# Two more looked-up features in a recommendation tower, and its looks, layers and gathers in another order

**Profile.** One profiled execution on the slowest core, in us unless ns is written; L12 is line 12 of the kernel. 1 busy time (PEld: TensorE's weight loads), 2 busy tenths in 40 slices (PEclk: granted clock), 3 DMA queues, 4 the chain that ended last, 5 costly groups with the idle time before them and its releaser, 6 DMA issues.

```text
span 531.3 us, 6733 instructions
## 1 busy us (share of the span) xinstructions
PE 427.3 (80%) x2320; PEld 342.9 (65%) x2320; DVE 296.0 (56%) x718; ACT 214.9 (40%) x480; POOL 295.2 (56%) x248
## 2 busy tenths in 40 slices
PE   0999779488888199998989179997998999989727
PEld 0776578367777177776687076876677675587616
DVE  2999769458677176485587044849197222322200
ACT  1334455426344252644342154635324544453302
POOL 6888308668676637585737407667674745550000
PEclk9999999979989699998999669999999999979958
DMA  8787684546548714582468711567274312420310
GB/s 205 201 230 207 164 216 128 133 107 161 154 117 198 177 34 107 133 208 64 113 170 199 164 29 45 133 158 179 55 185 100 87 36 49 110 73 1 80 27 1
DMA packets 40324, 65.60 MB, mean 123 GB/s; under 512 B 20489, under 2 KB 23177, under 8 KB 40292
## 3 DMA queue, kind: packets, MB, share of 16 engines
q1 hardware_dynamic: 32612, 49.45, 36.3%
q0 software_dynamic: 7680, 15.74, 12.6%
HBM read 56.63 MB, written 8.53 MB: 123 GB/s over the span
## 4 chain that ended last, share of the span: by engine, by line
PE 49%; DVE 14%; DMA 10%; SPq 8%; POOL 7%; ACT 7%; issue 5%; DVEq 0%; ACTq 0%
PE short_bank L523 16%; PE long_bank L413 13%; PE long_bank L436 11%; DVE one_hot L685 10%; POOL rows L376 7%; DMA whole_table<-in_tbl 7%; SPq L333 5%; PE short_bank L483 4%; PE long_bank L452 4%; DVE low_table L662 4%; ACT combined L569 3%; DMA scratch<-dots 2%; SPq L319 1%; DMA rows<-in_tbl,all_ids 1%; PE long_bank L467 1%
## 5 line engine op out<-in xcount | busy, mean ns | idle before, releaser
L376 POOL DMA_INDIRECT rows<-in_tbl,all_ids x240 | 294.3, 1226 | 178.7 <-PE short_bank L523 76.9
L685 DVE TENSOR_SCALAR one_hot<-spread_ids,chunk_row 128x512 fp32r<-128x512 int32 x368 | 151.0, 479 | 67.2 <-PE long_bank L413 65.6
L523 PE MATMUL short_bank<-combined 128*128 128x108 f32 x1024 | 130.1, 290 | 48.6 <-ACT combined L575 15.6
L413 PE MATMUL long_bank<-one_hot,high_table 125*128 125x512 f32 x368 | 148.1, 402 | 25.1 <-DVE one_hot L685 20.9
L523 PEld LDWEIGHTS short_bank<-combined 128*128 128x128 f32 x1024 | 127.6, 206 | 53.0 <-issue 36.2
L413 PE MATMUL long_bank<-one_hot,low_table 125*128 125x512 f32 x368 | 145.3, 395 | 0.0
L713 DVE COPY dots<-short_bank 32x108 f32<-32x108 f32 x256 | 69.6, 272 | 82.6 <-PE short_bank L523 71.3
L413 PEld LDWEIGHTS long_bank<-one_hot,high_table 125*128 125x128 f32 x368 | 70.4, 191 | 45.4 <-issue 28.3
L585 ACT COPY dots<-short_bank 32x108 f32<-32x108 f32 x256 | 61.2, 239 | 48.5 <-PE short_bank L523 45.5
L413 PEld LDWEIGHTS long_bank<-one_hot,low_table 125*128 125x128 f32 x368 | 70.4, 191 | 14.0
L547 ACT CAST high_table<-whole_table 125x1024 fp32r<-125x1024 f32 (+1 forms) x44 | 48.2, 1096 | 61.3 <-DMA whole_table<-in_tbl 61.3
(11 more groups left out here) (20 smaller groups left out, 101.5 us busy)
## 6 DMA issues: line engine op xcount, KB each, us to landing
whole_table<-in_tbl SPq DMA_DIRECT2D x36, 448.0 KB
spread_ids<-in_ids_by_feature SPq DMA_DIRECT2D x44, 256.0 KB, 4.7
scratch<-dots SPq DMA_DIRECT2D x32, 208.0 KB, 3.0
whole_table<-in_tbl SPq DMA_DIRECT2D x8, 560.0 KB
rows<-in_tbl,all_ids POOLq DMA_INDIRECT x240, 2.9
pairs<-scratch SPq DMA_DIRECT2D x96, 29.2 KB
whole_table<-in_tbl SPq DMA_DIRECT2D x36, 52.0 KB
scratch<-dots SPq DMA_DIRECT2D x32, 52.0 KB, 3.1
```

The source lines that it names most:

```text
L376: nc.gpsimd.indirect_dma_start(rows[:, t % 2, slot, :], None, tables[f][:, :], bass.IndirectOffsetOnAxis(ap=all_ids[:, t, slot - 1:slot], ...
L413: last = nc.tensor.matmul(long_use(job), table_parts[part][0:ROWS_K, s % TABLE_PLACES, c, :], one_hot[0:ROWS_K, (chunks_before(s) + c) % H ...
L523: last = nc.tensor.matmul(short_use(t, N_GROUPS + b)[:, q * SQUARE:(q + 1) * SQUARE], combined[:, t % 2, samples, :].rearrange("d j v -> d ...
L685: last = nc.vector.tensor_scalar(to, of, row, None, ALU.is_equal)
```

**Timings so far.**

| what | value |
|---|---|
| median of 3 runs | 539.11 us (535.05 to 539.77) |
| profiled execution | 532.93 us |
| its span in the trace | 531.3 us |
| TensorE (PE) busy | 427.3 us, 80% |
| VectorE (DVE) busy | 296.0 us, 56% |
| ScalarE (ACT) busy | 214.9 us, 40% |
| GpSimd (POOL) busy | 295.2 us, 56% |
| mean granted TensorE clock | 0.937 |
| moved by DMA | 65.60 MB, mean 123 GB/s |

**Computes.**

```python
e = jnp.stack([tbl_0[ids[:, 0]], ..., tbl_25[ids[:, 25]]], axis=1)
combined = jnp.concatenate([dense_features[:, None, :], sparse_features], axis=1)
interactions = jnp.einsum('bfd,bgd->bfg', combined, combined)
interactions_flat = interactions[:, _IU0, _IU1]
z = jnp.concatenate([dense_features, interactions_flat], axis=1)
h = jnp.concatenate([z, r_dense_features], axis=1)
h = jnp.maximum(h @ W_top1 + b_top1, 0.0)
h = jnp.maximum(h @ W_top2 + b_top2, 0.0)
y = h @ W_top3
```

**Change tried.** Features 4 and 8 (tables of 1250 rows) are looked up too, so 13 features are gathered and 13 looked up. One-hot places go from 15 to 20. A block's layers 1 and 2 now follow the dots of the next block's tile 0, and the looks follow those of tiles 1 to 3. The transposes of tile t+1 come in one piece after one step of the long work, and the gathers of tile t+2 always wait for them. The looked-up vectors of a block have one place instead of two halves, one of which was double. The moves for a block's tile 0 come in three pieces. The dots of a block are stored to scratch and loaded back once per block (per half in the last), with the loads of pairs spread among those of tables, and half of the last half's traffic is issued by ScalarE.

```diff
-LOOKED_UP = {0: 1250, 2: 1250, 1: 1000, 5: 1000, 7: 1000, 9: 1000, 17: 1000, 20: 1000, 22: 1000, 24: 1000, 25: 1000}
+LOOKED_UP = {0: 1250, 1: 1000, 5: 1000, 7: 1000, 2: 1250, 4: 1250, 8: 1250, 9: 1000, 17: 1000, 20: 1000, 22: 1000, 24: 1000,
+             25: 1000}
...
-HOT_PLACES = 15
+HOT_PLACES = 20
-SPLIT_AHEAD = 3
+SPLIT_AHEAD = 2
...
-LOOKS_AFTER = [range(0, 2), range(2, 5), range(5, 8), range(8, N_LOOK)]
-
-MOVED_TWICE = (0, PER_BLOCK)
-LATE_LOOK = 8
-
-LEAD = [12, 12, 12, 5]
+LOOKS_AFTER = [range(0), range(0, 4), range(4, 8), range(8, N_LOOK)]
+
+FIRST_MOVES = [(0, 8), (8, 11), (11, N_LOOK)]
+
+STEPS_BEFORE_TURN = 1
+
+LEAD = [HOT_PLACES, 10, 10, 10]
...
-    third = outs(m - 2, THIRD) if m > 1 else []
-    return [third + outs(m - 1, [0, 1]) + look(m + 1, LOOKS_AFTER[0]),
-            outs(m - 1, [2]) + look(m + 1, LOOKS_AFTER[1]),
-            outs(m - 1, [3, 4]) + look(m + 1, LOOKS_AFTER[2]),
-            look(m + 1, LOOKS_AFTER[3]) + outs(m - 1, [5])][u]
+    looks = look(m + 1, LOOKS_AFTER[u])
+    if m == 0 or u > 1:
+        return looks
+    return outs(m - 1, range(5)) if u == 0 else outs(m - 1, [5]) + looks[:1] + outs(m - 1, THIRD) + looks[1:]
...
-        first_looked_up = sb("first_looked_up", [P, N_LOOK, HALF_COLS])
-        last_looked_up = sb("last_looked_up", [P, 2, N_LOOK, HALF_COLS])
+        looked_up = sb("looked_up", [P, N_LOOK, COLS])
...
+                wait_for_dots(v)
+                if v < LAST:
+                    store(v, range(IN_QUAD))
+                    for s in looks[:2]:
+                        load_ahead(s)
+                    wait_for_scratch(v)
+
+                    per_look = -(-len(PAIR_LOADS) // len(looks[1:]))
+                    for i, s in enumerate(looks[1:]):
+                        if i > 0:
+                            load_ahead(s)
+                        load(v, PAIR_LOADS[i * per_look:(i + 1) * per_look])
...
+                else:
+
+                    store(v, range(IN_QUAD // 2))
+                    wait_for_scratch(v)
+                    load(v, PAIR_LOADS[0::2])
...
-                if layer_steps(t):
-
-                    pool.wait_ge(dots_done, (t + 1) * FILLS)
-                else:
-
-                    pool.wait_ge(turned_done, (t + 2) * N_GROUPS)
+
+                pool.wait_ge(turned_done, (t + 2) * N_GROUPS)
                 gather(t + 2)
...
-                for kind, of, i in JOBS[t]:
-                    if kind == "look":
-                        look_up(of, i)
-                    elif i in THIRD:
-                        layer3(of)
-                    else:
-                        for _ in layer1(of, i) if i in FIRST else layer2(of, i - LAYER1):
-                            for _ in range(turns_per_step):
-                                next(turns, None)
-                for _ in turns:
+                steps = long_steps(JOBS[t])
+                if t + 1 < TILES:
+                    for _ in range(STEPS_BEFORE_TURN):
+                        next(steps, None)
+                    turn_tile(t + 1)
+                for _ in steps:
                     pass
...
+                        for a, b in FIRST_MOVES:
+                            if i == b - 1:
+                                move_looks(of * PER_BLOCK, a, b)
...
+            for j in range(IN_QUAD // 2, IN_QUAD):
+                for to, of in store_dots(v, j):
+                    nc.scalar.dma_start(to, of).then_inc(stored(v)[0], 16)
```

More of the change, by code:

```diff
@@ L62 @@
 PAIR_SLICES = K_TILES - 1
-PAIR_LOADS = PAIR_SLICES * IN_QUAD
+PAIR_LOADS = [(k, j) for k in range(PAIR_SLICES) for j in range(IN_QUAD)]
 STORES = 2 * IN_QUAD
@@ L69 @@
 UNITS = [(m, 0, COLS) for m in range(LAST)] + [(LAST, 0, HALF_COLS), (LAST, HALF_COLS, COLS)]
+UNIT_ENDS = [m * PER_BLOCK + b // P for m, a, b in UNITS]
 OUTS = LAYER1 + LAYER2 + 1
 FIRST, SECOND, THIRD = range(LAYER1), range(LAYER1, LAYER1 + LAYER2), range(LAYER1 + LAYER2, OUTS)
-LOOKS_AFTER = [range(0, 2), range(2, 5), range(5, 8), range(8, N_LOOK)]
-MOVED_TWICE = (0, PER_BLOCK)
-LATE_LOOK = 8
-LEAD = [12, 12, 12, 5]
+LOOKS_AFTER = [range(0), range(0, 4), range(4, 8), range(8, N_LOOK)]
+FIRST_MOVES = [(0, 8), (8, 11), (11, N_LOOK)]
+STEPS_BEFORE_TURN = 1
+LEAD = [HOT_PLACES, 10, 10, 10]
 MAKE_AFTER_FILL = 1
@@ L111 @@
 NUMBER = {job: i for i, job in enumerate(JOB_ORDER)}
-def layer_steps(t):
-    return sum(LAYER1 for kind, _, i in JOBS[t] if kind == "out" and i not in THIRD)
 def chunks_before(s):
@@ L143, in moves_by, with unit_of, unit_tiles @@
 def moves_by(t):
-    return t + 1 + sum(t >= twice for twice in MOVED_TWICE)
+    return t + 1 + (len(FIRST_MOVES) - 1) * (t // PER_BLOCK + 1)
+def unit_of(t):
+    v = next(i for i, end in enumerate(UNIT_ENDS) if t < end)
+    return v, t - UNITS[v][0] * PER_BLOCK - UNITS[v][1] // P
+def unit_tiles(v):
+    return (UNITS[v][2] - UNITS[v][1]) // P
 def pair_rows():
@@ L183, in build @@
         identity = sb("identity", [P, P])
-        first_looked_up = sb("first_looked_up", [P, N_LOOK, HALF_COLS])
-        last_looked_up = sb("last_looked_up", [P, 2, N_LOOK, HALF_COLS])
+        looked_up = sb("looked_up", [P, N_LOOK, COLS])
         combined = sb("combined", [P, 2, P, BAND])
-        dots = sb("dots", [P, 2, VECTORS, HALF_QUADS])
+        dots = sb("dots", [P, VECTORS * PER_BLOCK * QUADS])
         dense_cols = sb("dense_cols", [P, 2, COLS])
@@ L231, in build @@
         dots_by_dve = sem("dots_by_dve")
-        scratch_stored = [sem(f"scratch_stored{h}") for h in range(2)]
-        pairs_loaded = [sem(f"pairs_loaded{h}") for h in range(2)]
+        scratch_stored = [sem(f"scratch_stored{i}") for i in range(3)]
+        pairs_loaded = [sem(f"pairs_loaded{i}") for i in range(3)]
         y_stored = sem("y_stored")
@@ L256, in group_views, with unit_dots, unit_scratch @@
                     short_use(t, g)[:, 0:n * P].rearrange("d (s p) -> d p s", s=n))
+        def unit_dots(v):
+            m, a, b = UNITS[v]
+            return dots[:, VECTORS * a // IN_QUAD:VECTORS * b // IN_QUAD].rearrange("p (v q) -> p v q", v=VECTORS)
+        def unit_scratch(v):
+            return block_scratch if v < LAST else half_scratch[v - LAST]
         def dots_views(t, b, j):
-            h, u = divmod(t % PER_BLOCK, PER_HALF)
+            v, u = unit_of(t)
             at = u * QUADS + b * PER_BANK
@@ L262, in dots_views, with stored, loaded, store_dots @@
                 "p (q c) -> p c q", q=PER_BANK)
-            return dots[j * BAND:(j + 1) * BAND, h, :, at:at + PER_BANK], of[:, j * VECTORS:(j + 1) * VECTORS, :]
-        def pairs_rows(h, k, j):
+            return unit_dots(v)[j * BAND:(j + 1) * BAND, :, at:at + PER_BANK], of[:, j * VECTORS:(j + 1) * VECTORS, :]
+        def stored(v):
+            return scratch_stored[max(0, v - LAST + 1)], STORES * 16 * (v + 1 if v < LAST else 1)
+        def loaded(v):
+            return pairs_loaded[max(0, v - LAST + 1)], len(PAIR_LOADS) * 16 * (v + 1 if v < LAST else 1)
+        def store_dots(v, j):
+            a, r = j * BAND, VECTORS - WRAP_SPRAY
+            of, to = unit_dots(v), unit_scratch(v)
+            return [(to[:, j, 1:VECTORS, :], of[a:a + BAND, 1:VECTORS, :]),
+                    (to[r:VECTORS, j, VECTORS:WRAPPED, :], of[a + r:a + VECTORS, 0:REACH, :])]
+        def load_pairs(v, k, j):
             step = IN_QUAD * WRAPPED + 1
             at = step * F_PER_K * k + j * WRAPPED + 1
-            own = scratch[h].rearrange("f j g q -> (f j g) q")[at:at + step * F_PER_K]
-            return own.rearrange("(f k) q -> f k q", k=step)[:, 0:REACH]
+            of = unit_scratch(v).rearrange("f j g q -> (f j g) q")[at:at + step * F_PER_K]
+            of = of.rearrange("(f k) q -> f k q", k=step)[:, 0:REACH]
+            quads = unit_tiles(v) * QUADS
+            to = UNITS[v][1] + j * quads
+            return pairs[0:K_PAIRS, k, to:to + quads], of
         @block.sync
@@ L308, in load_weights, with wait_for_dots, store, wait_for_scratch @@
                     sp.dma_start(bias2[:], b2.rearrange("(k p) -> p k", p=P)).then_inc(weights_loaded, 16)
[L310 to L327, removed]
-                    sp.wait_ge(job_done, NUMBER["out", m - 1, LAYER1 - 1] + 1)
[L330 to L334, removed]
+            def wait_for_dots(v):
+                sp.wait_ge(dots_by_act, UNIT_ENDS[v] * FILLS)
+                sp.wait_ge(dots_by_dve, UNIT_ENDS[v] * FILLS)
+                if 0 < v < LAST:
+                    sp.wait_ge(*loaded(v - 1))
+            def store(v, js):
+                for j in js:
+                    for to, of in store_dots(v, j):
+                        sp.dma_start(to, of).then_inc(stored(v)[0], 16)
+            def wait_for_scratch(v):
+                sp.wait_ge(*stored(v))
+                if 0 < v <= LAST + 1:
+                    m = UNITS[v][0]
+                    sp.wait_ge(job_done, NUMBER["out", m - 1, LAYER1 - 1] + 1)
+            def load(v, which):
+                for k, j in which:
+                    to, of = load_pairs(v, k, j)
```

(159 more changed lines are left out.)

19 lines of the change are left out of this document (8 added, 11 removed).

**Estimate beforehand.** TensorE was taken to carry most of the time, with VectorE bounding before the first dots. About 39 us of added matmuls against 48 us given back made about 9 us less: 530 us, range 512 to 550.

**After the run.** New time over old: 1.0604, so slower.

The changed kernel takes 568.78 us (median of 10 runs, 565.34 to 573.17) where the kernel before takes 537.97 us (median of 10, 531.11 to 539.77): the ratio is 1.0604, 95% interval 1.0557 to 1.0652. Ratios here compare executions in the faster of two states alone, so they need not be the quotients of the medians. It is slower by some 31 us. The profiled execution took 568.8 us, its span is 566.7 us.

A forecast was written before the change was run, and what follows sets the result against it.

The forecast's parts named there:

- 39 us on 160 more matmuls: TensorE: two added features, 20 more chunks in each of four blocks; sixteen matmuls take 3.88 us, so about 39 us more.
- in all 48 against 39: Whole kernel: the new order gives back 48 us, the added matmuls cost 39, so about 9 us less.
- The two largest terms: Blocks 0 and 1: earlier gathers run under looks or layers, regaining 20 of 30 and 14 of 21.6 idle us.
- a term of 5 us: Last move: two features in place of eleven, and a table queue no longer waiting behind pairs, give 5 us.
- The rival: Three look-holding tiles per block: VectorE falls behind, half of 48 returns, about 552 us; slower by over 1% had chance 0.27.
- The start was to take 10 us more: Before the first dots VectorE bounds: one-hots and splits cost about 5 us per added feature, 10 in all.
- The tail was to give 6 us: Tail: one wait for pairs takes 12.9 us and two queues now share that traffic, giving 6 us.

**Why the prediction was wrong.**

The main cause of the outcome is the two added looked-up features. With them alone in the old order, and 13 one-hot places for 15, the kernel took 584.8 us, 47.4 more than before; in the new order they cost 43.1 us (525.7 without, 568.8 with). The new order, which is here the rest of the change, is no part of the loss: alone it took the kernel from 537.4 to 525.7 us.

**The cost was forecast about right.** The prediction put 39 us on 160 more matmuls. TensorE was busy 39.7 us longer with 13 features than with 11 in the new order (470.2 against 430.5, with 32 transposes fewer), and the price in time was 43 to 47 us: 10 to 13 us in the start (all before the first dots) and in each of the three blocks in which looks, the lookups of a feature for a block, are made.

**The step that failed is "in all 48 against 39".** The prediction let the new order give back 48 us; it gave back 11.7 with eleven features and 16.0 with thirteen. The sum had no term for new waits. With the new order alone TensorE was idle for 90.1 us, where it was idle for 104.0 before. Within that its waits for VectorE, for one-hots and for copies of dots, rose from 24.4 us to 57.4, and the rest of its idle time fell from 79.6 us to 32.7. So 47 us came free, and 33 of them went into waits that the sum had at nothing.

**That 47 is near 48 is luck.** The two largest terms gave 34 us of the idle time of blocks 0 and 1 to the gathers. But TensorE waited for gathered rows for 8.2 us in all, and with the new order alone for 5.9: 2.3 us came from there. Of the 51 us of idle time in these blocks 27 were two waits of 11.5 and 15.6 us at their ends, in which ScalarE stood still for a table that SyncE had issued behind twelve loads of pairs. TensorE's waits for ScalarE's moves and transposed rows fell from 29.5 to 8.5 us. The prediction had this cause, but in a term of 5 us together with the smaller last move.

With the new order alone, block 0 shortened by 4.2 us (114.8 to 110.6) and block 1 by 5.6 (124.7 to 119.1), but the start grew by 4.2 and block 2 by 6.1 (112.6 to 118.7). Between the two profiled executions nothing was gained up to the first dots of tile 12 (422.0 and 422.5 us); the whole gain lies behind them, where no looks are made: 6.5 us up to the dots of tile 15 and 4.7 after.

**Where the freed time went: into waits for VectorE.** TensorE's wait for one-hots was 20.9 us before, 45.0 with the new order alone and 49.9 with everything changed; some 14 us of each is the first wait of the execution. Its wait for VectorE's copies of dots was 3.5, 12.4 and 15.1 us. The new order gives the looks only three tiles of each block, and splits a table two looks ahead where it was three. Before, VectorE was ahead and waited 65.6 us for free places; now it waits 62 us for ScalarE's high parts. With splits three ahead again as the only edit the changed kernel took 552.7 us, 16 less; so that much of its time comes from the shorter lead.

**The rival was named, and priced too low.** The prediction had VectorE falling behind in the tiles that hold the looks as its strongest way to the other side, at 552 us (half of the 48 makes 554). The mechanism is there, but it does not stand alone. When TensorE's matmuls for the two features were cut to 2 of 20, the time did not fall (576.9 us): TensorE waited 77.1 us for one-hots, and its clock was lower. When VectorE's one-hots and splits for them were cut instead, it fell to 551.8. When one-hots were halved and splits made three ahead, it fell to 541.1, and the chain that ended last was then TensorE's (68% of the span, VectorE 2%). A look of ten chunks needs 5.4 us of VectorE and 4.6 us of TensorE side by side; that easing the one uncovers the other fits these runs, but no run shows it by itself.

The Trainium skill (Perfetto Trace Analysis, "Identifying the Most-Contended Engine") says that the most contended engine is the one with the highest occupancy and to optimize it first, and warns that for TensorE the busy share says little of how near it is to its limit. By the rule alone TensorE, busy 83% of the span where VectorE is busy 60%, would have been the place to cut. Here 144 matmuls less did not shorten the run, though its lower clock may be part of that, and easing VectorE did.

**Smaller terms.** The start was to take 10 us more and took 16.7: 12.5 with the two features and 4.2 with the order. The tail was to give 6 us and gave 4.3 (42.7 to 38.4 from tile 15's dots on), with the wait for pairs down from 12.9 to 8.2.

**What stays open.** How the 43 us part between VectorE, TensorE and the chain of table, high part and split was not settled, since the cuts don't add up. With both the matmuls and the one-hots of the two features cut, the time was still 556.4 us, 31 above that with eleven features; a lower clock (0.925) and what was left in (tables, splits, copies) are mixed there. Which part of the new order makes VectorE late beyond the lead of the splits, the three tiles or the later loads of ids, was not tried alone.

**What to carry to other kernels.**

Before gathers are traded for matmuls, read how long the busiest engine waits for gathered rows. Here that was 8.2 of 104 us of TensorE's idle time; GpSimd lost 42 us of work and the time did not follow. Idle time that ends at one releaser is not a gain to be booked when that releaser gets faster: look which supplier comes last next (here one-hots and splits), and what its spare time is in that stretch. When a change mixes a new load with a new order, run each alone first: the two runs that did so said more than any cut inside.

**What was not expected of the hardware.**

In this case TensorE did the same work more slowly after it had stood idle. With its matmuls for two features cut, VectorE's pace left it idle for 9 us of a 20 us stretch at the start (30 to 50 us of the span). The granted clock was 0.59 and 0.55 in the two stretches of matmuls that followed (50 to 57 and 63 to 70 us), and looks of 16 matmuls took 6.6 and 6.8 us there, where they take 3.9 us at the full clock. Those values lie near the lower of the clock's two levels, 1.2 GHz, half of 2.4. The Trainium skill (TensorE: Matmul & The Clock Gate, "Part 1: The HAM clock gate") says that "the default state is throttled, and activity releases the throttle"; these rows agree with it. Over the run the clock fell from 0.945 to 0.904, and the kernel with less work was 8 us slower; how much of that the clock makes is not shown. For an experiment that cuts TensorE's work this means that the cut can change the price of the work that is left.
